# A decoder layer on 8 cores: weight decoding without clamps, the cross stage in halves, and a new order of the last matmuls

**Profiler page.** The page is one execution under the profiler, slowest core; times in us unless marked ns, Lnnn a source line. Parts: engine busy times, 40 slices in busy tenths (PEclk is TensorE's granted clock), DMA queues, the critical chain, the costliest instruction groups (busy, mean ns, idle before and its releaser), DMA issues. The chain is left out here.

```text
span 480.7 us, 3799 instructions; the slowest of 8 cores (470.9 to 480.7 us)
## 1 busy us (share of the span) xinstructions
PE 370.2 (77%) x1088; PEld 186.1 (39%) x1094; DVE 390.0 (81%) x423; ACT 238.1 (50%) x280; POOL 278.6 (58%) x128
## 2 busy tenths in 40 slices
PE   3895899399999566976882347948999799975694
PEld 1343644274444133544530124323444234343361
DVE  0677499999799598799706868999999999999803
ACT  1542324536657463675302617676575756757300
POOL 1068364467568388397506019969768697776300
PEclk9999799779999978898697567977999979996788
DMA  8999964988646693364465009997363642330001
GB/s 188 335 334 289 312 234 120 243 251 280 223 175 196 172 302 137 132 215 149 172 208 179 40 12 322 293 299 244 132 251 99 232 162 89 133 130 0 0 0 45
DMA packets 26645, 88.08 MB, mean 183 GB/s; under 512 B 3712, under 2 KB 4864, under 8 KB 26560
## 3 DMA queue, kind: packets, MB, share of 16 engines
q1 hardware_dynamic: 25472, 83.64, 55.0%
q10 hardware_dynamic: 1152, 4.19, 2.5%
HBM read 76.29 MB, written 8.91 MB: 177 GB/s over the span
## 5 line engine op out<-in xcount | busy, mean ns | idle before, releaser
L170 ACT ACTIVATE terms<-code 128x1024 f32<-128x1024 int32 x198 | 201.7, 1027 | 139.1 <-DVE ring L192 111.9
L192 DVE SCALAR_TENSOR_TENSOR ring<-terms,ring 128x1024 f32<-128x1024 f32 x198 | 231.3, 1217 | 8.4 <-ACT terms L170 7.3
L233 POOL TENSOR_TENSOR ring<-ring,scale_rows 128x1024 f32<-128x1024 f32 x65 | 163.1, 2533 | 58.0 <-DVE ring L192 57.0
L223 POOL TENSOR_SCALAR ring<-code 128x1024 f32<-128x1024 int32 x22 | 82.1, 3734 | 90.0 <-DMA code<-in_codes 43.1
L980 PE MATMUL gu<-ring,x2T 128*128 128x512 f32 (+1 forms) x192 | 89.5, 621 | 11.4 <-ACT hT L1060 11.3
L223 DVE TENSOR_SCALAR ring<-code 128x1024 f32<-128x1024 int32 x44 | 70.9, 1629 | 15.6 <-DMA code<-in_codes 15.2
L406 PE MATMUL qkv_acc<-x_all,w_qkv_slots 128*128 128x512 f32 x128 | 58.2, 614 | 9.6 <-DMA w_qkv_slots<-in_w_qkv 9.6
L980 PEld LDWEIGHTS gu<-ring,x2T 128*128 128x128 f32 x192 | 40.6, 218 | 56.4 <-issue 38.5
L408 PE MATMUL qkv_acc<-w_qkv_slots,x_all 128*128 128x512 f32 x96 | 41.9, 592 | 0.0
L406 PEld LDWEIGHTS qkv_acc<-x_all,w_qkv_slots 128*128 128x128 f32 x128 | 24.9, 197 | 41.4 <-issue 30.1
L1005 PE MATMUL y_acc<-late,hT 128*128 128x512 f32 x64 | 28.5, 599 | 0.0
(11 more groups left out here) (109 smaller groups left out, 331.2 us busy)
## 6 DMA issues: line engine op xcount, KB each, us to landing
code<-in_codes SPq DMA_DIRECT2D x58, 512.0 KB, 5.1
w_qkv_slots<-in_w_qkv SPq DMA_DIRECT2D x18, 512.0 KB, 10.5
spill<-ring SPq DMA_DIRECT2D x16, 512.0 KB, 7.1
late<-spill SPq DMA_DIRECT2D x16, 512.0 KB, 7.6
scale_rows<-in_scales SPq DMA_DIRECT2D x12, 512.0 KB, 6.7
ctx_raw<-in_ctx SPq DMA_DIRECT2D x8, 512.0 KB, 5.0
wo_slots<-in_w_o SPq DMA_DIRECT2D x8, 512.0 KB, 4.6
code<-in_codes ACTq DMA_DIRECT2D x8, 512.0 KB, 4.8
```

Of the source, the lines that this page charges most:

```text
L170: self.nc.scalar.activation(self.terms[:, p % 2], self.code[:, p % CODES], ACT.Prelu, scale=slope, bias=offset, alpha=bend).then_inc(self. ...
L192: self.nc.vector.scalar_tensor_tensor(out=acc, in0=self.terms[:, p % 2], scalar=limit, in1=acc, op0=cut, op1=ALU.add).then_inc(self.step_d ...
L223: return ops.tensor_scalar(self.ring[:, p % RING], self.code[:, p % CODES], BASE[0], BASE[1], ALU.max, ALU.min)
L233: self.nc.gpsimd.tensor_tensor(acc, acc, rows, ALU.mult).then_inc(self.weight_ready, 1)
```

**Starting point.**

| | before |
|---|---|
| time, median of 2 runs (lowest, highest) | 482.54 us (481.24, 483.83) |
| the profiled execution: time | 482.5 us |
| the profiled execution: span of its slowest core | 480.7 us |
| VectorE busy | 390.0 us (81%) |
| TensorE busy | 370.2 us (77%), mean granted clock of the core 0.875 |
| GpSimd busy | 278.6 us (58%) |
| ScalarE busy | 238.1 us (50%) |
| VectorE's clamps of codes, 44 | 70.9 us |
| GpSimd's clamps of codes, 22 | 82.1 us |
| terms on ScalarE, 198 | 201.7 us |
| steps on VectorE, 198 | 231.3 us |

**Computes.**

```python
q = rotary(x @ Wq); k = rotary(x @ Wk); v = x @ Wv            # 16 heads of 64
attn = softmax(where(causal, q @ k.T, -1e9) / sqrt(64)) @ v
x = layernorm(x + attn @ Wo)
q1, q2 = fake_quant(x), fake_quant(ctx)                       # round, clip to 0..255
x = layernorm(x + q1 @ q2)
Wg, Wu, Wd = (NF4[codes] * absmax for each of gate, up, down) # 16 table values, blocks of 64
y1 = x @ Wg + x @ g_lora_a @ g_lora_b
y2 = x @ Wu + x @ u_lora_a @ u_lora_b
x3 = relu(y1) * y2
out = layernorm(x + x3 @ Wd + x3 @ d_lora_a @ d_lora_b)       # 2752 wide
```

**Patch.**

- The table values are fitted again. The sum starts from the code itself. The first term is a Prelu of a Prelu of the code: a new ScalarE instruction, `bend`, writes the inner one into the tile's ring slot, one duo ahead. The other two terms are bent once. All clamps of codes, on VectorE and GpSimd, are gone.
- In the cross stage the chain is done in halves of 512 columns, the scaling moves from ScalarE to VectorE and is one with the first normalization, and two of the duo's three stages are done at the end of attention.
- The second normalization only subtracts the mean before the barrier; its reciprocal root is computed after it, and goes into the relu's scale squared and into x1.
- In the feed-forward stage the copies of the turned x come ahead of the terms on ScalarE, the low-rank product comes behind the first four gate matmuls, the turn of a chunk and the down product of the one before it stand between gate and up, and the stages at which ScalarE and VectorE take the hidden chunks are given as lists, for the most part earlier ones.

```diff
 X_DUOS = 1
+X_AHEAD = 2
 EARLY = A_DUOS + B_DUOS + X_DUOS
...
+GAIN = 0.1256921887397766
+OFFSET = -1.5167782306671143
+BEND = (-1.3815627098083496, 14.677836418151855, -0.7572996616363525)
 TERMS = [
-    (0.276221451623912, -3.2262637931035005, 12.80748296551824, -29.45306436059134, ALU.max),
-    (-35.25298073705982, 43.569111255159, 0.4284150072228207, -100.8266690707233, ALU.max),
-    (-14.422006316370132, 198.335248656345, 2.2482013868811066, 82.51451996544816, ALU.min),
+    (1.0, -3.5929782390594482, 0.05771597847342491, 9.377386093139648, ALU.min),
+    (1.348509430885315, -7.160867691040039, 1.0508439540863037, 3.5359556674957275, ALU.min),
+    (-0.24255770444869995, 3.0726890563964844, -0.8874959945678711, 2.2590270042419434, ALU.min),
 ]
 STEPS = len(TERMS)
 
@@ -79,10 +81,6 @@
 
     n = (p - SPILL) % TILES
     return n, (GU_TILES[n] if n < len(GU_TILES) else None)
...
 
+    def bend(self, act, p):
+
+        slope, offset, below = BEND
+        old = p - RING
+        act.wait_ge(self.code_landed[p % CODES], 16 * (p // CODES + 1))
+        if 0 <= old < SPILL:
+            act.wait_ge(self.spill_stored[old], 16)
+        elif old >= SPILL:
+            act.wait_ge(self.weight_used, old - SPILL + 1)
+        self.nc.scalar.activation(self.ring[:, p % RING], self.code[:, p % CODES], ACT.Prelu, scale=slope,
+                                  bias=offset, alpha=below).then_inc(self.bent, 1)
+
     def term(self, act, stage):
 
         duo, j = divmod(stage, STEPS)
         j += 1
-        slope, offset, bend, _, _ = TERMS[j - 1]
+        slope, offset, below, _, _ = TERMS[j - 1]
+        if stage == 0:
+            self.bend(act, 0)
+            self.bend(act, 1)
         for p in (2 * duo, 2 * duo + 1):
             if j == 1:
-                act.wait_ge(self.code_landed[p % CODES], 16 * (p // CODES + 1))
+                act.wait_ge(self.bent, p + 1)
+            source = self.ring[:, p % RING] if j == 1 else self.code[:, p % CODES]
             wait(act, self.step_done, self.count(p, j) - 2)
-            self.nc.scalar.activation(self.terms[:, p % 2], self.code[:, p % CODES], ACT.Prelu, scale=slope,
-                                      bias=offset, alpha=bend).then_inc(self.term_ready, 1)
-
+            self.nc.scalar.activation(self.terms[:, p % 2], source, ACT.Prelu, scale=slope, bias=offset, alpha=below
+                                      ).then_inc(self.term_ready, 1)
+            if (j, p % 2) in ((2, 1), (3, 0)) and duo + 1 < DUOS:
+                self.bend(act, 2 * duo + j)
 
     def step(self, dve, stage):
 
         duo, j = divmod(stage, STEPS)
         j += 1
         _, _, _, limit, cut = TERMS[j - 1]
-        for p in (2 * duo, 2 * duo + 1) if j == 1 else ():
-            if not clamped_by_gpsimd(p):
-                self.base(dve, self.nc.vector, p).then_inc(self.clamp_ready, 1)
         for p in (2 * duo, 2 * duo + 1):
             acc = self.ring[:, p % RING]
             dve.wait_ge(self.term_ready, self.count(p, j))
-            if j == 1 and clamped_by_gpsimd(p):
-                dve.wait_ge(self.base_ready, sum(clamped_by_gpsimd(q) for q in range(p + 1)))
-            elif j == 1:
-                dve.wait_ge(self.clamp_ready, sum(not clamped_by_gpsimd(q) for q in range(p + 1)))
-            else:
+            if j > 1:
                 dve.wait_ge(self.step_done, self.count(p, j - 1))
-            self.nc.vector.scalar_tensor_tensor(out=acc, in0=self.terms[:, p % 2], scalar=limit, in1=acc,
+            summand = self.code[:, p % CODES] if j == 1 else acc
+            self.nc.vector.scalar_tensor_tensor(out=acc, in0=self.terms[:, p % 2], scalar=limit, in1=summand,
                                                 op0=cut, op1=ALU.add).then_inc(self.step_done, 1)
 
     def scaled(self, eng, p):
@@ -212,21 +219,6 @@
 
...
-    def base(self, eng, ops, p):
-
-        old = p - RING
-        eng.wait_ge(self.code_landed[p % CODES], 16 * (p // CODES + 1))
-        if 0 <= old < SPILL:
-            eng.wait_ge(self.spill_stored[old], 16)
-        elif old >= SPILL:
-            eng.wait_ge(self.weight_used, old - SPILL + 1)
-        return ops.tensor_scalar(self.ring[:, p % RING], self.code[:, p % CODES], BASE[0], BASE[1], ALU.max, ALU.min)
-
-    def bases(self, pool, duo):
-        for p in (2 * duo, 2 * duo + 1):
-            if clamped_by_gpsimd(p):
-                self.base(pool, self.nc.gpsimd, p).then_inc(self.base_ready, 1)
-
     def scale(self, pool, duo):
         for p in range(2 * duo, min(2 * duo + 2, TILES - 1)):
             acc, rows = self.scaled(pool, p)
@@ -234,13 +226,8 @@
 
     def on_gpsimd(self, pool, first, end):
 
-        if first == 0:
-            self.bases(pool, 0)
-        for duo in range(first, end):
-            if duo + 1 < DUOS:
-                self.bases(pool, duo + 1)
-            if duo:
-                self.scale(pool, duo - 1)
+        for duo in range(max(first, 1), end):
+            self.scale(pool, duo - 1)
         if end == DUOS:
             self.scale(pool, DUOS - 1)
 
@@ -482,20 +469,29 @@
     def half(self, x, h):
...
 
-    def finish(self, dve, out, x, last):
+    def mean(self, dve, last):
+
+        self.then(dve, last)
+        self.then(dve, self.nc.vector.bn_aggr(self.mv[:], self.stats[:]))
+
+    def rate(self, dve):
+
         nc = self.nc
         root_in, root, inv, tmp = (self.rstd[:, i:i + 1] for i in range(4))
-        self.then(dve, last)
-        self.then(dve, nc.vector.bn_aggr(self.mv[:], self.stats[:]))
         nc.vector.tensor_scalar(root_in, self.mv[:, 1:2], EPS, None, ALU.add).then_inc(self.var_ready, 1)
 
         dve.wait_ge(self.root_done, 1)
         self.then(dve, nc.vector.reciprocal(inv, root))
-        self.then(dve, nc.vector.tensor_tensor(tmp, inv, inv, ALU.mult))
-        self.then(dve, nc.vector.tensor_tensor(tmp, tmp, root_in, ALU.mult))
+        self.then(dve, nc.vector.scalar_tensor_tensor(out=tmp, in0=inv, scalar=root_in, in1=inv, op0=ALU.mult,
+                                                      op1=ALU.mult))
         self.then(dve, nc.vector.tensor_scalar(tmp, tmp, -0.5, 1.5, ALU.mult, ALU.add))
         self.then(dve, nc.vector.tensor_tensor(inv, inv, tmp, ALU.mult))
-        return nc.vector.tensor_scalar(out, x, self.mv[:, 0:1], inv, ALU.subtract, ALU.mult)
+        return inv
+
+    def finish(self, dve, out, x, last):
+        self.mean(dve, last)
+        inv = self.rate(dve)
+        return self.nc.vector.tensor_scalar(out, x, self.mv[:, 0:1], inv, ALU.subtract, ALU.mult)
...
+            for stage in range(END, END + X_AHEAD):
+                deq.term(act, stage)
...
+            for stage in range(END, END + X_AHEAD):
+                deq.step(dve, stage)
...
         def _(pool):
-            deq.on_gpsimd(pool, A_DUOS + B_DUOS, EARLY)
+            pool.wait_ge(q_done, 2)
+            for duo in range(A_DUOS + B_DUOS, EARLY):
+                deq.scale(pool, duo - 1)
 
         @block.tensor
         def _(pe):
-            pe.wait_ge(q_done, 1)
-            for kt in range(KT):
-                last = nc.tensor.transpose(q_turned[:, kt], q1[:, kt * P:(kt + 1) * P], ident_b[:])
-            last.then_inc(q_turned_done, 1)
-            pe.wait_ge(q_copied, 1)
+            for n in range(2):
+                pe.wait_ge(q_done, n + 1)
+                for k in range(HT):
+                    kt = n * HT + k
+                    last = nc.tensor.transpose(q_turned[:, n, k], q1[:, kt * P:(kt + 1) * P], ident_b[:])
+                last.then_inc(q_turned_done, 1)
             pe.wait_ge(x_added, 2)
             for n in range(2):
                 for kt in range(KT):
-                    last = nc.tensor.matmul(acc[:, n], q1T[:, kt], ctx_q[:, kt, n * BANK:(n + 1) * BANK],
-                                            start=kt == 0, stop=kt == KT - 1)
-            last.then_inc(acc_done, 1)
+                    if n == 0 and kt % HT == 0:
+                        pe.wait_ge(q_copied, kt // HT + 1)
+                    last = nc.tensor.matmul(acc[:, n], q1T[:, kt], part(ctx_q[:, kt], n), start=kt == 0,
+                                            stop=kt == KT - 1)
+                last.then_inc(acc_done, 1)
 
         @block.scalar
         def _(act):
             ln1.root(act)
-            deq.term(act, FIRST)
-            act.wait_ge(x_ready, 1)
-            nc.scalar.activation(xq[:], x1[:], ACT.Identity, scale=qc[:, 4:5]).then_inc(scaled, 1)
-            deq.term(act, FIRST + 1)
-            act.wait_ge(clamped, 1)
-            nc.scalar.activation(q1[:], xq[:], ACT.Copy, bias=-(ROUND + QMID), accum_out=row_sum[:]).then_inc(q_done, 1)
-            act.wait_ge(q_turned_done, 1)
-            nc.scalar.activation(q1T[:], q_turned[:], ACT.Copy).then_inc(q_copied, 1)
-            for stage in range(FIRST + 2, EARLY * STEPS):
+            for n in range(2):
+                act.wait_ge(clamped, n + 1)
```

(167 more changed lines are left out.)

3 lines of the change are left out of this document (removed).

**Estimate beforehand.** The prediction took VectorE to bound decoding, at about 9.7 us a duo. Savings of 9 (feed-forward), 10 (cross stage), 8 (tail) and 6 us (projections and attention), 33 us together, gave 449 us, range 437 to 464.

**Effect.** Run time went down by 8.8%.

The changed kernel took 439.5 us (median of 11 runs, 436.8 to 462.6) against 481.9 us before (median of 10, 478.6 to 492.5). The ratio is 0.912, with a 95% interval from 0.909 to 0.916. In some executions of every kernel the cores of one die or of both show a lower clock and take some per cent longer, and the ratios leave those executions out, while the medians and the ranges are over all of them.

A forecast was written before the change was run, and what follows sets the result against it.

The forecast's parts named there:

- VectorE bounds feed-forward decoding, and its clamps leave: Feed-forward decoding, 300 to 450 us: VectorE never pauses, about 9.7 us a duo, 41.3 us of it clamps, which the change deletes.
- A duo of tiles decoded in about 9.0 us, 9 us saved in feed-forward: Feed-forward decoding: ScalarE and VectorE alternate over two PSUM buffers, about 9.0 us a duo, 9 us off for 17 duos.
- Cross stage in halves, 10 us: Cross stage: two of three decoding stages leave, halved chain, half the normalization behind the barrier; about 20 us instead of 30.
- Behind the last decoded tile, 8 us: After the last decoded tile: earlier last-chunk handover, turn and down before up, hide some 8 of TensorE's 22 us.
- Projections and attention, 6 us: Projections and attention: clamps go, but weight loads, TensorE and the softmax chain limit much of that time; 6 us off.
- The way to end slower, at 486 us: Decoding: ScalarE's bends hold up its other work, 10.3 us a duo, 33 duos cost 20 us; slower by over 2%: 0.02.

**Why the prediction was right, and what it mis-sized.**

**Main cause.** The kernel got faster mainly because the clamps of the weight codes left VectorE, and with them its waits for GpSimd. With the new decoding alone, and everything else as before, the kernel took 450.1 us (ratio 0.937) and gained 33 of the 43.5 us of span. In the kernel before, VectorE's 44 clamps took 70.9 us on the slowest core, a mean of 1629 ns, and 67.1 us on core 5, a mean of 1543 ns. With all 44 kept, and GpSimd's clamps left out and its scaling cut to 8 of 1024 columns instead, they took 29.3 us on core 5, 684 ns each, and the kernel took 435.3 us against 479.6 us and more. So 0.86 us of each clamp, 37.8 us in all, was not its own work: VectorE stood in it while GpSimd's instruction ran. The timeline of the kernel before shows one such wait:

```profile
332.69 5.10 POOL L233 TENSOR_TENSOR ring<-ring,scale_rows 128x1024 f32<-128x1024 f32 x2 [0.38 <-DVE ring L192]
...
333.65 4.69 DVE L223 TENSOR_SCALAR ring<-code 128x1024 f32<-128x1024 int32 x2
...
337.87 3.94 POOL L223 TENSOR_SCALAR ring<-code 128x1024 f32<-128x1024 int32 x1
...
338.26 6.98 DVE L192 SCALAR_TENSOR_TENSOR ring<-terms,ring 128x1024 f32<-128x1024 f32 x6
```

GpSimd multiplies from 332.69 to 337.79 us. Two clamps that need 0.69 us each take 4.69 us, and end at 338.34 us, just after it. The steps that follow aren't held, though GpSimd works again from 337.87 us: six of them take 6.98 us. They read one operand from PSUM. The new decoding's first step also has an operand in PSUM, and took 1217 to 1219 ns.

The Trainium skill's SBUF — State Buffer, section "SBUF: two separate sides", says that VectorE and GpSimd share one pair of SBUF ports as an exclusive lock for a whole instruction, taken by a VectorE instruction in a two-port mode, or with two SBUF inputs against a GpSimd instruction that reads SBUF. The held clamp (4.69 us for two) and the step that wasn't held (6.98 us for six) agree with it; that the clamp, with its one SBUF input, ran in a two-port mode no run here shows.

Leaving out only GpSimd's own 22 clamps gained nothing (ratio 1.011, interval 0.997 to 1.025). The scaling, 65 multiplies of about 2.5 us, was enough to hold the clamps.

TensorE's granted clock rose with the change too, from 0.875 to 0.929 on the slowest cores. In feed-forward decoding it can't be the cause, since VectorE had 0.9 us of idle ahead of its steps and decoded at its own pace. In attention it may be a part: in the kernel before, the cores at a clock of 0.91 there took 92.5 to 94.7 us, two at 0.85 took 95.9 and 98.1 us. No run here holds the clock and changes the decoding.

**VectorE bounds feed-forward decoding, and its clamps leave: right.** Only 0.9 us of idle stood ahead of its steps before; now 24.6 us do. The prediction took the 41.3 us of clamps in 150 us as VectorE's work, and GpSimd doesn't occur in it. Two thirds of that was waiting: 20 clamps at 684 ns are 13.7 us. The conclusion held, since the change removes the instructions that wait. That it held although the reason behind the number was missed is in part luck.

**A duo of tiles decoded in about 9.0 us, 9 us saved in feed-forward: right, by two misses that offset each other.** The alternation of ScalarE and VectorE over two buffers was the right picture: 8.7 us a duo. The stretch saved 11.2 us on the slowest core (9.4 in the mean of the eight), and 16.9 us (15.1) with the new decoding alone, more than priced. Of the 5.7 us between these two kernels 4.6 are lost at the start of the stage, which the prediction doesn't have: the first step comes 1.1 us after the transposes with the decoding alone, and 5.7 us after them in the changed kernel, which computes the second normalization's rate there, beside GpSimd's multiplies. With one wait added, so that GpSimd starts behind that rate, the stretch took 1.2 us less. The prediction counted this deferral only as a gain of the cross stage.

**Cross stage in halves, 10 us: right.** It fell by 10.9 us; with that part of the change alone, by 10.4 us, in a kernel of 473.8 us. With the new decoding alone it fell by 4.2 us too, so that these two gains overlap: in the kernel before, the tiny and the wide instructions of its normalization took 2.17 and 2.79 us beside GpSimd's work, and the new cross stage holds GpSimd back there.

**Behind the last decoded tile, 8 us: right.** It fell by 7.9 us, and by 7.6 us where the new order of the feed-forward stage was added to the new cross stage with the old decoding. The cause was the predicted one, the handover of the last chunk ahead of the last two stages. What the prediction left out is that the order can cost before it pays: with the old decoding the stretch ahead of this part grew by 2.7 us in the mean of the eight cores, and 5.3 us of span were left.

**Projections and attention, 6 us: this is the term that was mis-sized.** They gave 13.4 us: 2.8 and 10.6 on the slowest cores, 5.3 and 7.9 in the mean of the eight. The prediction held that weight loads, TensorE and the softmax chain limit much of that time and gave the clamps little of it. But VectorE works in the softmax chain too, and its waits for GpSimd lengthen it: the normalizations of the heads, 16 in all, took 17.0 us before and 13.4 after, and the five clamps of codes in attention, 4.1 us, are gone. That is 7.7 us; the other 2.9 are not traced to an instruction, and the clock above may be in them. In the projections 15 clamps of VectorE, 22.7 us, are gone, and its 16 additions with both inputs in SBUF took 8.4 us instead of 13.6; only 2.8 us of that shortened the stage there, where VectorE now has 41 us of idle ahead of its steps. With GpSimd all but idle and every VectorE clamp kept, attention was 9.3 us shorter. The sum came out at 43.4 us instead of 33, which is why 439.5 us lies below the 449 us forecast and near the low end of its range of 437 to 464 us.

**The way to end slower, at 486 us: it didn't come.** It asked for 10.3 us a duo, from a ScalarE congested by its bends. Its price was also a little high: 20 us more for 33 duos and 18 us back from cross stage and tail make 484 to 485 us, not 486. ScalarE did become the fullest engine of the stretch (134.8 of 148 us), but VectorE waited for it only 1.5 us a duo.

The parts measured one by one add up to 50.1 us of span (32.9, 9.7 and 7.5), and together they gave 43.5. The overlap in the cross stage (3.7 us) and the start of the feed-forward stage are most of what is missing. In the mean of the eight cores they add up to 47.8 us (32.9, 9.6 and 5.3), and together they gave 42.4. What is left open is how the 33 us of the decoding divide between the clamps' own work and their waits in the changed kernel itself, since no run removed the first and kept the second. What is known is that with VectorE's clamps kept and the waits gone decoding took 8.1 us a duo, less than the 8.7 us of the new decoding.

**What to carry to other kernels.**

Before pricing a VectorE instruction, look at its shortest and its mean time: where the mean is twice the shortest and the long ones end with an instruction of GpSimd, the difference is waiting (here 623 ns at the shortest, 1629 in the mean), and what must move is either the instruction or GpSimd's work beside it. A wait added to GpSimd moves the stall to the next wide instruction of VectorE that reads and writes SBUF: here two small ones got 3.5 us shorter, the wide one behind them 1.9 us longer, and 1.2 us were left. A last handover to TensorE can be brought ahead of decoding work that TensorE needs only later: here two stages earlier shortened the end by 7.6 to 7.9 us, of which 5.3 us were left with the old decoding in the mean of the eight cores.

**What was not expected of the hardware.**

- A clamp of 128x1024 on VectorE, reading and writing SBUF, took 0.69 us with GpSimd all but idle and up to 2.9 us beside it (2.89 us at 283.58 us, where GpSimd's clamps were left out). The step with one PSUM operand had a mean of 1216 to 1222 ns over the whole span of these kernels, whatever GpSimd did.
- One-column instructions were held as well where they had two SBUF inputs (0.16 and 0.22 us became 2.09 and 1.79 us), while the one-column scalings by a constant kept a mean of 154 ns, 16 times, in attention, where GpSimd was busy for much of the time.
- GpSimd was a little slower too where VectorE had clamps: its scale multiply took 2533 ns before, 2538 ns with its own clamps left out, and 2372 ns after.
